# Two blocks kept on chip between a graph layer and the stage that finishes it, with loads moved ahead

## The edit

The last two blocks of layer three (18 and 19) are not stored to `z`. They stay in `aggT`, which now lies in memory that both stages share, and the finishing stage takes the blocks in the order 18, 19, 0, 1, ..., 17. While layer three runs, the SyncE queue loads the input rows of blocks 18 and 19 (behind turns 8 and 12) and blocks 0, 1 and 2 of `z` (behind turns 17, 18 and 19) into buffers of the shared memory; the semaphores of these loads live through both stages. The finishing stage loads the other fifteen blocks and the input rows of eighteen. The rings keep their sizes (three and four), with the two blocks in `aggT` beside them. To make room, buffers that layer three does not use give their memory to the two early blocks of input rows, and other scratch tensors are laid over the shared memory.

```diff
 # graph_layers, SyncE
-                    sp.wait_ge(x["copied"], C * (g + 1))
-                    sp.dma_start(z[layer % 2][t, :, :, 0:cols(t)], f.aggT[t % 2][:, :, 0:cols(t)]).then_inc(kept[t % 2], 16)
+                    if layer < L - 1 or t < NB - 2:
+                        sp.wait_ge(x["copied"], C * (g + 1))
+                        sp.dma_start(z[layer % 2][t, :, :, 0:cols(t)], f.aggT[t % 2][:, :, 0:cols(t)]).then_inc(kept[t % 2], 16)
+                if layer == L - 1 and t in ROWS_AT:          # (8, 12)
+                    residual(ROWS_AT.index(t))
+                if layer == L - 1 and t >= NB - 3:
+                    early(t - NB + 3)
+            def residual(o):
+                if o == 0:
+                    for r in range(4):
+                        sp.wait_ge(put[r], 16 * NB * (L - 1))
+                else:
+                    sp.wait_ge(x["wt"], C)
+                sp.dma_start(k.xr[o][:], x_rows[NB - 2 + o]).then_inc(k.x_in[o], 16)
+            def early(b):
+                sp.wait_ge(kept[b % 2], 16 * ((L - 1) * NB // 2 + b // 2 + 1))
+                sp.wait_ge(x["lo"], C * (L * NB - 2 + b))
+                sp.dma_start(f.X[b][:, :, 0:cols(b)], z[(L - 1) % 2][b, :, :, 0:cols(b)]).then_inc(k.z_got[b], 16)
...
             for q in range(2):
-                sp.wait_ge(kept[q], 16 * (L * NB // 2))
+                sp.wait_ge(kept[q], 16 * (L * NB // 2 - 1))
 # finish_gcn
+    order = [NB - 2, NB - 1] + list(range(NB - 2))
+    def z_at(o):
+        return f.X[3 + o] if o < 2 else f.X[(o - 2) % 3]
 # finish_gcn, SyncE
-            for b in range(3):
-                sp.dma_start(f.X[b][:, :, 0:cols(b)], z_in[b, :, :, 0:cols(b)]).then_inc(z_got[b], 16)
-                sp.dma_start(f.xr[b][:], x_rows[b]).then_inc(x_in[b], 16)
+            for b in (2, 3):
+                sp.dma_start(f.xr[b][:], x_rows[order[b]]).then_inc(x_in[b], 16)
...
-            for b in range(3, NB):
-                sp.wait_ge(x["turned"], 4 * (b - 2))
-                sp.dma_start(f.X[b % 3][:, :, 0:cols(b)], z_in[b, :, :, 0:cols(b)]).then_inc(z_got[b % 3], 16)
-                ge(sp, x["normed"], 4 * (b - 3))
-                sp.dma_start(f.xr[b % 4][:], x_rows[b]).then_inc(x_in[b % 4], 16)
+            for b in range(4, NB):
+                if b >= 5:
+                    sp.wait_ge(x["turned"], 4 * (b - 2))
+                    sp.dma_start(z_at(b)[:, :, 0:cols(b)], z_in[order[b], :, :, 0:cols(b)]).then_inc(z_got[(b - 2) % 3], 16)
+                sp.wait_ge(x["normed"], 4 * (b - 3))
+                sp.dma_start(f.xr[b % 4][:], x_rows[order[b]]).then_inc(x_in[b % 4], 16)
 # finish_gcn, ScalarE
-                    act.wait_ge(z_got[b % 3], 16 * (b // 3 + 1))
+                    if b >= 2:
+                        act.wait_ge(z_got[(b - 2) % 3], 16 * ((b - 2) // 3 + 1))
```

More of the change, by code:

```diff
@@ L605, in graph_layers @@
     m.counters += k.match_in + k.own_in
+    ROWS_AT = (8, 12)
     def runs(b):
@@ L1122, in finish_gcn @@
     x = {n: m.sem(f"fin_{n}") for n in names}
-    z_got = [m.sem(f"fin_z_got{i}") for i in range(3)]
-    x_in = [m.sem(f"fin_x_in{i}") for i in range(4)]
+    z_got, x_in = k.z_got, k.x_in + [m.sem(f"fin_x_in{i}") for i in range(2)]
+    m.counters += k.z_got + k.x_in
     put = [m.sem(f"fin_put{i}") for i in range(8)]
@@ L1132, in each_turn, with runs, edges, plain @@
             body(t)
[L1134 to L1138, removed]
+    order = [NB - 2, NB - 1] + list(range(NB - 2))
+    kinds = "".join(m.kinds[b] for b in order)
+    def runs(o):
+        return 0 <= o < NB
+    def edges(o):
+        return runs(o) and kinds[o] == "E"
+    def plain(o):
+        return runs(o) and kinds[o] == "P"
+    def nth(o):
+        return kinds[:o].count(kinds[o])
+    def cols(o):
+        return 4 * m.lanes(order[o])
+    def tile(o, j):
+        return m.tile(order[o], j)
+    def z_at(o):
+        return f.X[3 + o] if o < 2 else f.X[(o - 2) % 3]
     with nc.Block() as block:
@@ L1142, in _ @@
         def _(sp):
-            for b in range(3):
-                sp.dma_start(f.X[b][:, :, 0:cols(b)], z_in[b, :, :, 0:cols(b)]).then_inc(z_got[b], 16)
-                sp.dma_start(f.xr[b][:], x_rows[b]).then_inc(x_in[b], 16)
+            for b in (2, 3):
+                sp.dma_start(f.xr[b][:], x_rows[order[b]]).then_inc(x_in[b], 16)
             prep.load(sp)
             def keep(b):
-                q = m.nth(b) % 2
+                q, at = nth(b) % 2, m.nth(order[b])
                 sp.wait_ge(x["normed"], 4 * (b + 1))
-                rows = x2_dram[4 * m.nth(b) * P:4 * (m.nth(b) + 1) * P, :].rearrange("(t p) f -> p t f", p=P)
+                rows = x2_dram[4 * at * P:4 * (at + 1) * P, :].rearrange("(t p) f -> p t f", p=P)
                 sp.dma_start(rows, f.x2[q][:]).then_inc(kept[q], 16)
-            for b in range(3, NB):
-                sp.wait_ge(x["turned"], 4 * (b - 2))
-                sp.dma_start(f.X[b % 3][:, :, 0:cols(b)], z_in[b, :, :, 0:cols(b)]).then_inc(z_got[b % 3], 16)
-                ge(sp, x["normed"], 4 * (b - 3))
-                sp.dma_start(f.xr[b % 4][:], x_rows[b]).then_inc(x_in[b % 4], 16)
-                if m.edges(b - 4):
+            for b in range(4, NB):
[4 more added lines that the diff above has]
+                sp.dma_start(f.xr[b % 4][:], x_rows[order[b]]).then_inc(x_in[b % 4], 16)
+                if edges(b - 4):
                     keep(b - 4)
@@ L1162, in _ @@
             for b in range(NB - 4, NB):
-                if m.edges(b):
+                if edges(b):
                     keep(b)
@@ L1172, in body @@
                     if runs(t):
-                        i, n = m.tile(t, j)[0], 4 * t + j
-                        if m.edges(t):
-                            pool.wait_ge(x["made"], 4 * m.nth(t) + j + 1)
+                        i, n = tile(t, j)[0], 4 * t + j
+                        if edges(t):
+                            pool.wait_ge(x["made"], 4 * nth(t) + j + 1)
                         else:
@@ L1218, in body @@
                     for j in range(4):
-                        n, lanes = 4 * b + j, m.tile(b, j)[1]
+                        n, lanes = 4 * b + j, tile(b, j)[1]
                         dve.wait_ge(x_in[b % 4], 16 * (b // 4 + 1))
@@ L1233, in body @@
                     dve.wait_ge(x["root2"], b + 1)
-                    at = slice(m.tile(b, 0)[0], m.tile(b, 0)[0] + 4)
+                    at = slice(tile(b, 0)[0], tile(b, 0)[0] + 4)
                     v.link(nc.vector.reciprocal(f.rstd2[q][:], f.std2[q][:]))
@@ L1237, in body @@
                     nc.vector.tensor_tensor(f.rstd2[q][:], f.rstd2[q][:], f.leaves[:, at], ALU.add).then_inc(x["ready"], 1)
-                    if m.plain(b):
-                        dve.wait_ge(x["ready"], b + m.nth(b) + 1)
+                    if plain(b):
+                        dve.wait_ge(x["ready"], b + nth(b) + 1)
                         v.link(nc.vector.tensor_tensor(f.nmr[q][:], f.nmr[q][:], f.rstd2[q][:], ALU.mult))
                         nc.vector.tensor_tensor(f.rstd[q][:], f.rstd[q][:], f.rstd2[q][:], ALU.mult).then_inc(x["ready"], 1)
-                if m.edges(t):
+                if edges(t):
                     for j in range(4):
@@ L1246, in body @@
                         ge(dve, put[n % 8], 16 * (n // 8))
-                        nc.vector.tensor_scalar(f.out[n % 8][:], f.x2[m.nth(t) % 2][:, j, :], f.rstd2[t % 2][:, j:j + 1], None,
+                        nc.vector.tensor_scalar(f.out[n % 8][:], f.x2[nth(t) % 2][:, j, :], f.rstd2[t % 2][:, j:j + 1], None,
                                                 ALU.mult).then_inc(x["made"], 1)
@@ L1266, in body @@
                     b = t + 3
-                    act.wait_ge(z_got[b % 3], 16 * (b // 3 + 1))
+                    if b >= 2:
+                        act.wait_ge(z_got[(b - 2) % 3], 16 * ((b - 2) // 3 + 1))
                     for c in range(C):
-                        nc.scalar.activation(f.X[b % 3][:, c, 0:cols(b)], f.X[b % 3][:, c, 0:cols(b)], ACT.Relu,
+                        nc.scalar.activation(z_at(b)[:, c, 0:cols(b)], z_at(b)[:, c, 0:cols(b)], ACT.Relu,
                                              scale=s.scale[:, c:c + 1], bias=s.shift[:, c:c + 1]).then_inc(x["act_x"], 1)
@@ L1275, in body @@
                 if runs(t):
-                    q, e = t % 2, m.nth(t)
-                    act.wait_ge(x["ready"], t + 1 + m.nth(t) + 1 if m.plain(t) else t + 1 + m.kinds[:t].count("P"))
-                    if m.edges(t):
+                    q, e = t % 2, nth(t)
+                    act.wait_ge(x["ready"], t + 1 + nth(t) + 1 if plain(t) else t + 1 + kinds[:t].count("P"))
+                    if edges(t):
                         ge(act, kept[e % 2], 16 * (e // 2))
@@ L1282, in body @@
                         n = 4 * t + j
-                        if m.plain(t):
+                        if plain(t):
                             ge(act, put[n % 8], 16 * (n // 8))
```

(35 more changed lines are left out.)

## What the kernel has to compute

```
def gcn(x, W, b, gamma, beta, edge_index):          # 3 layers
    norm = dinv[src] * dinv[dst]                     # with self loops
    for l in range(3):
        h = x @ W[l].T
        agg = segment_sum(h[src] * norm[:, None], dst, N) + b[l]
        mean, var = agg.mean(0), agg.var(0)          # over all nodes
        x = relu(gamma[l] * (agg - mean) * rsqrt(var + 1e-5) + beta[l])
    return x

x = layernorm(x + gcn(x, ...))
x = layernorm(x + messages(x, ...))                  # second network, along the edges
```

## Where the time went without the edit

| what | us |
|---|---|
| time, median of 3 runs (lowest, highest) | 1652.86 (1648.44, 1658.84) |
| the profiled execution's own time | 1654.69 |
| its span | 1653.0 |
| TensorE busy in the span | 1322.7 (80%) |
| VectorE busy in the span | 1117.2 (68%) |
| ScalarE busy in the span | 902.3 (55%) |
| GpSimd busy in the span | 897.5 (54%) |

### Profiler output for the unedited kernel

The page is one execution under the profiler, slowest core; times in us unless marked ns, Lnnn a source line. Parts: engine busy times, 40 slices in busy tenths (PEclk is TensorE's granted clock), DMA queues, the critical chain, the costliest instruction groups (busy, mean ns, idle before and its releaser), DMA issues. The chain is left out here.

```text
span 1653.0 us, 24539 instructions
## 1 busy us (share of the span) xinstructions
PE 1322.7 (80%) x7509; PEld 1122.2 (68%) x7509; DVE 1117.2 (68%) x3189; ACT 902.3 (55%) x1789; POOL 897.5 (54%) x788
## 2 busy tenths in 40 slices
PE   3775799999999799999987999994554435999981
PEld 3664687888877688888876888883443324777760
DVE  7558466556566576767846877885787765677772
ACT  3760344333334576767664766643666663566663
POOL 5772667777774667878734243220333343356655
PEclk8887799999999899999998999996666667999995
DMA  2001888778777667677655665637888863255544
GB/s 65 3 2 34 297 277 278 246 256 264 262 234 260 218 224 252 236 256 264 238 189 164 212 220 186 218 112 237 330 331 329 321 270 79 61 110 131 132 99 106
DMA packets 133078, 330.64 MB, mean 200 GB/s; under 512 B 34420, under 2 KB 66828, under 8 KB 130132
## 3 DMA queue, kind: packets, MB, share of 16 engines
q1 hardware_dynamic: 80372, 185.94, 32.1%
q0 software_dynamic: 52576, 143.13, 28.7%
HBM read 166.39 MB, written 167.16 MB: 202 GB/s over the span
## 5 line engine op out<-in xcount | busy, mean ns | idle before, releaser
L1050 PE MATMUL ps_b<-yhi,whi 128*128 128x492 f32 (+1 forms) x960 | 398.1, 415 | 20.8 <-ACT aggT L942 16.3
L1050 PE MATMUL ps_b<-ylo,whi 128*128 128x492 f32 (+1 forms) x960 | 379.1, 395 | 0.0
L1050 PE MATMUL ps_b<-yhi,wlo 128*128 128x492 f32 (+1 forms) x960 | 379.0, 395 | 0.0
L942 ACT COPY aggT<-ps_b 128x492 f32<-128x492 f32 (+1 forms) x240 | 137.6, 574 | 314.2 <-PE ps_b L1050 314.0
L860 DVE BATCH_NORM_STATS2 stat<-aggT 128x6 f32<-128x492 f32 (+1 forms) x240 | 161.9, 677 | 151.4 <-ACT aggT L942 148.3
L702 POOL DMA_INDIRECT rows<-rows_out,node_at x160 | 185.7, 1161 | 110.6 <-ACT rows_out L948 64.7
L1050 PEld LDWEIGHTS ps_b<-yhi,whi 128*128 128x128 f32 x960 | 185.7, 193 | 52.1 <-ACT aggT L942 16.6
L1050 PEld LDWEIGHTS ps_b<-yhi,wlo 128*128 128x128 f32 x960 | 184.5, 192 | 38.5
L1050 PEld LDWEIGHTS ps_b<-ylo,whi 128*128 128x128 f32 x960 | 185.8, 193 | 30.3 <-issue 0.5
L1178 POOL DMA_INDIRECT out<-fin_out,node_at x80 | 79.4, 992 | 185.8 <-DVE fin_out L1247 97.2
L709 POOL TENSOR_TENSOR X<-X,own_row 128x1016 f32<-128x1016 f32 x40 | 96.3, 2410 | 131.6 <-ACT X L926 131.3
(11 more groups left out here) (407 smaller groups left out, 2941.9 us busy)
## 6 DMA issues: line engine op xcount, KB each, us to landing
z<-aggT SPq DMA_DIRECT2D x30, 1016.0 KB, 5.1
z<-aggT SPq DMA_DIRECT2D x30, 984.0 KB, 6.0
x_rows<-R SPq DMA_DIRECT2D x80, 256.0 KB, 3.9
fin_xr<-x_rows SPq DMA_DIRECT2D x20, 1024.0 KB, 9.3
X<-z SPq DMA_DIRECT2D x20, 1016.0 KB
X<-z SPq DMA_DIRECT2D x20, 984.0 KB
x<-fin_x SPq DMA_DIRECT2D x10, 1024.0 KB, 10.1
fin_X<-z SPq DMA_DIRECT2D x10, 1016.0 KB, 14.2
```

What stands on the lines that cost most here:

```text
L942: nc.scalar.copy(f.aggT[t % 2][:, j, 0:cols(t)], f.ps_b[j % 2][:, 0:cols(t)]).then_inc(x["copied"], 1)
L1050: o = nc.tensor.matmul(f.ps_b[j % 2][:, 0:n], w[:, c, j * P:(j + 1) * P], y[g % 2][:, c, 0:n], start=(c == 0 and i == 0), stop=(c == C - 1 ...
```

## Forecast, written ahead of the run

The prediction took the finishing stage as bound by an ordered hand-over, then transfers: 14 us from the first block, 6 from the next four, 1 or 2 from the drain, less 0 to 2, net about 21, so 1632 us, range 1621 to 1645.

## Measured

About level: a run takes 0.45% less time than it did.

The change makes the kernel faster by less than half a per cent: 1646.21 us median of 20 runs (1637.0 to 1653.24) against 1652.67 us before (1648.44 to 1659.05), a ratio of 0.9955 with a 95% interval of 0.9942 to 0.9967, so 6.5 us where 21 were forecast.

What follows compares the result with a forecast made beforehand.

Steps and rivals of the forecast that it cites:

- The transfer limit: Finishing stage: after the hand-over, transfers set its time, DMA engines 0.84 to 0.93 busy; 7.2 MB less at 333 GB/s saves 22 us.
- The early loads as 5.2 of the 7.2 MB: Finishing stage: three blocks and two blocks of input rows, loaded during layer three, count in full among the 7.2 MB saved.
- this idle stretch: Finishing stage's first turns: DMA idles until the first normalised block frees a row buffer; part of the counter-case, about 1654 us.
- The 0 to 2 us that the early loads were to cost layer three: Layer three: early loads run beside it, TensorE fully busy and DMA engines 0.75; a loss of 0 to 2 us.
- The first block 14 us sooner and four blocks at 8.5 us: Finishing stage's start: first block normalised about 14 us sooner; next four at VectorE's pace, 8.5 us instead of 10, giving 6 us.
- The steady blocks unchanged: Finishing stage: the other fifteen blocks keep their 10 us each, since the rings are the same.
- The drain that was to shorten by 1 or 2 us: End of the finishing stage: the two blocks with most stores no longer come last, which may save 1 or 2 us.

## Review

### Why the prediction was wrong

**The main cause.** The forecast of 1632 us (1621 to 1645) took the finishing stage for one that goes at the rate of its transfers, 333 GB/s, and counted 22 us for the 7.2 MB that the change takes out of it; the kernel took 1646.21 us. The stage was not bound by that rate, neither before nor after the change. Its pace is that of a closed loop through two queues that work in order. On SyncE the load of a block stands behind the load of input rows, which waits until an earlier block is normalised; on ScalarE that normalisation stands behind the relu of a block that is still being loaded. One round is 14.8 us for the load, 2.9 for the relu, 2.9 for the normalisation and 0.9 for the issues before the next block load, 21.5 us for two blocks, and the traces show 21.6, before and after. With each block load put one place forward in SyncE's queue, ahead of a row load, and nothing else changed, two blocks take 17.6 us, the stage (from the last copy of layer three to the last scatter of the output) 203.2 us instead of 226.7, and the kernel 1624.56 us: 0.9844 of the time before (0.9805 to 0.9883), where the change alone gives 0.9955. The change leaves this loop as it was, and so can gain only what its first blocks gain, once. The 14.8 us of the load are themselves transfers under way, so fewer bytes in each round would have shortened the loop: with the input rows cut to a quarter blocks landed in 8.8 to 10.2 us and two blocks took 17.6. But the bytes that the change saves are those of the first blocks, and each later round moves what it moved before.

**The transfer limit, wrong.** The forecast read 0.84 to 0.93 of busy DMA time and 333 GB/s as a stage full of transfers. These are means: in slices of 1 us the engines move some 415 GB/s or stop, before as after, about 4 us in each round of the loop. With the block load moved forward the same stage moves 412 GB/s. The 47.7 us that ScalarE waited for blocks fitted both readings, full engines or late loads; the slices and the order of SyncE's queue, in the same trace, tell them apart. The Trainium skill's page "DMA: Bandwidth & Descriptors", section "Where 436 GB/s comes from", gives 435 GB/s as the ceiling of the ports and about 358 GB/s as a core's limit at the memory side, a memory stack's 716 GB/s shared by two cores, and says that between HBM and SBUF the memory side binds. The 412 GB/s over 40 us, with one core running, lie under the first and above the second, so 358 GB/s was no limit here.

**The early loads as 5.2 of the 7.2 MB, wrong.** The forecast counted the early loads' bytes in full. With the three blocks and two blocks of input rows loaded at the start of the finishing stage again, the stage takes 226.8 us instead of 226.7. They were loaded into a stretch that had room: with the early loads the DMA engines move 1 GB/s from 1140 to 1150 us, since every buffer is full and the queue waits for the first normalised block. The prediction had named this idle stretch as a part of what might bring the kernel back to its old time; the stretch came, and the gain of the shorter hand-over stayed. The 0 to 2 us that the early loads were to cost layer three do not show: TensorE is busy 79.46 us of the 80 from 1040 to 1120 us, before and after.

**The first block 14 us sooner and four blocks at 8.5 us, mis-sized.** The forecast let nothing start before the first load had landed. But VectorE works out the factors of the normalisation meanwhile, until 1133.64, and the first relu starts at 1134.79, so the load held it up by 1.1 us. The first normalisation starts 28.8 us after the last copy, where it was 35.7: 6.8 us sooner. The next ones follow at 9.3, 13.1, 9.6 and 8.4 us, 10.1 on the mean. The 13.1 is the loop's first round: the third block's normalisation stands behind the relu of the sixth block, whose load went out only at 1160.06. For 7.1 us before that SyncE issued nine small weight loads; with these moved to where its queue waits, that interval is 9.4 us and the stage takes 221.6.

**The steady blocks unchanged, right, for a wrong reason.** Two blocks take 21.8 us before (five pairs from 1225.71 to 1334.48) and 21.9 after (five from 1215.57 to 1324.89), 10.9 us a block rather than 10. The forecast put that on the rings and the transfers. With the rings left at three and four buffers and only the queue's order changed it falls to 17.6 us for two.

**Where the 7.1 us come from.** The barrier no longer waits for the last store: VectorE's first instruction of the stage starts 3.1 us after the last copy instead of 6.0. And the relus of the first two blocks no longer wait for their data, the first 1.1 us beyond the factors, the second 2.1. Together that is 6.2 us of the 6.8 by which the first normalisation starts sooner. The rest is not traced. One thing more fell away in these turns: before, that normalisation stood behind the relu of the fourth block, which waited 2.8 us for a load issued at 1150.73, right behind a load of 0.5 KB that had held SyncE's queue for 15.75 us. The lead is 6.6 us at the fifth block, whose first scatter comes 76.7 us after the last copy instead of 83.3, and 7.1 us at the last scatter. With the early loads taken back the gain over the stage is the same, so the two blocks kept on chip are enough for it. The drain that was to shorten by 1 or 2 us did not: from the last scatter to the next stage's first gather it takes 14.0 us, where it took 13.8.

**What stays open.** At 17.6 us for two blocks the DMA engines move 412 GB/s and VectorE is busy 36 us of 40. With the input rows cut to a quarter two blocks still take 17.6 us, with 326 GB/s and no engine waiting for a load from 1200 to 1300 us, so VectorE and its hand-offs are enough to hold that pace; whether the transfers would hold it as well, were VectorE faster, was not tried.

### What to carry to other kernels

A DMA share of 0.9 is not yet a limit by transfers: look at slices of a microsecond for stops, and ask of each load what stood before it in its queue and when its buffer had come free. Where a queue works in order, a load that waits for a late event also holds every load behind it that could go, so put first what can be issued first. Data loaded ahead were worth nothing here, where they only emptied a stretch in which the buffers were full anyway; a load sent 7.1 us sooner at the entry to the loop gave 5.1.

### What the runs showed that I had not expected

Five block buffers with the loads issued two places earlier, and three buffers with each load one place earlier, came to nearly the same pace (17.6 us for two blocks, with five buffers up to 20.3 in the last pairs). So the order alone did it, and it costs no memory. Moving nine small loads, some 770 KB in all, out of the way of one block load shortened the stage by 5.1 us, most of what the change itself gave. And a load of 0.5 KB, issued behind one of 520 KB, held SyncE's queue for 8.2 us in the kernel after and for 15.75 in the kernel before, where six block and row loads went ahead of it.
